# Making the first fifteen row-maximum events of an attention inside the projection stage before it

## The chip, the cores and the metric

The kernel is one program on one core of a Trainium2 chip. The metric is the device time of one execution in microseconds (us), taken as the median of three runs; lower is better. The trace is one further execution, recorded by the hardware profiler.

## The reference, cut to what matters

Two transformer layers run over one sequence of 2048 tokens of width 512. The change lies in the second layer, between its projections and its causal attention of 16 heads of 32 with a window of 1024:

```python
qkv = einsum('bnh,hm->bnm', x, w_qkv); q, k, v = split(qkv, 3)   # 16 heads of 32
q, k = rmsnorm(q), rmsnorm(k); q, k = rotary(q), rotary(k)
scores = where(causal & (q_idx - k_idx <= 1024), q @ k.T / sqrt(32), -1e30)
out = softmax(scores) @ v; out = out @ w_out
```

The first layer, the mixture of experts, and the routed block that ends the program are the same before and after.

## The kernel before, in words

Tokens go in 16 tiles of 128 (NT = 16, P = 128). Four tiles make a query block of 512 columns (BT = 4, TB = 512, NB = 4). Heads go in pairs, eight of them. Every product that needs precision is three passes (`mm3`: high by high, high by low, low by high; lines 73 to 75).

**The projection, `stage_qkv` (line 1440).** For each tile t, TensorE (PE) runs, in this order: the queries (12 matmuls of 512 columns), the keys (12), eight transposes of the tile before, and the values of the tile two before (12). ScalarE (ACT) squares the queries and keys out of PSUM (line 1595), takes the root, copies the transposes (1586) and the values (1610) out of PSUM. VectorE (DVE) turns the queries (`turned(t, 0)`, lines 1690 to 1698), takes the means, turns the keys (`turned(t, 1)`), makes the inverses (1681) and subtracts for the low parts (1669). GpSimd (POOL) multiplies (1653). SyncE (SP) issues the stores of each tile's heads (1474, four of 256 KB) and values (1497, 512 KB) to DRAM, and for the first head pair reads back blocks 0 to 2 of queries and keys (`first_pair`, 1491). The values of even tiles use PSUM bank 4, those of odd tiles bank 5. The stage ends with values(13), values(14), the transposes of tile 15, values(15).

**The attention, `stage_attend1` (line 1760).** The engines meet at the stage's start. A unit is one pair and one query block, eight units to a turn of the loop. Before the scores of a unit can be made, the maximum of each query's scores is needed; a list `sequence` holds the events for it: a *chunk* is one matmul of queries by up to 512 keys (line 1991) and one reduction on DVE (2210 where the diagonal is masked, 2213 elsewhere); after a unit's chunks, `negate` (2221 to 2227) puts the negated maxima into `mrow`, and a *rows* event transposes them (1996) and ACT copies them as two extra rows into the queries (2157). Events rotate over three PSUM banks, so PE runs at most three ahead of DVE. `due` says how many events each step owes: 17 before the first scores, 16 more in the first step. Units of block 0 have 10 chunks, of block 1 16, of blocks 2 and 3 24 each; the rows of a unit stand after six chunks of the next.

A step makes scores (2013), exponentials on ACT (2138), causal masks on POOL for diagonal key tiles (`masked`, 2107 and 2108, counted in `cut_done`), and the product with the values (2050), which waits for the mask, and at a pair's first step for the pair's values (`v_in`). All four key tiles of block 0 are diagonal. POOL starts with a wait for all the stores of queries, keys and values (`v_out`, `qk_out`), then makes iotas and fills two rows of the other pair's keys (2113) ahead of its first mask:

```python
for n in range(2):
    pool.wait_ge(G.v_out[n], 16 * NT // 2)
    pool.wait_ge(G.qk_out[n], 64 * NT // 2)
...
pool.memset(raw(k[1][K3:KM, :, :]), 1.0).then_inc(far_ones, 1)
```

At the stage's start SP issues the last value store, ACT the last four head stores; SP then waits for all of them, loads the first pair's values (1839), block 3 of its queries and keys (1861), all of the second pair (1834, 1839), the router's scores to every partition (1865), and weights. DVE ranks those router scores (2249) from the ninth step on, after a wait for their load.

Of the kernel before, what the change touches and what calls it, by code (L numbers as in the profile page):

```python
# [1439 lines left out]
def stage_qkv(nc, G, I, S):  # L1440
# [8 lines left out]
    G.qk_out, G.v_out = qk_out, v_out  # L1449
    with ExitStack() as stack:  # L1450
# [12 lines left out]
        vs = M.sb("vs", [P, 2, H0, 2 * HD])  # L1463
        scores = G.kvb[0:NT, 0, :]
        vbuf = [vs[:, t % 2, :, :] for t in range(NT - 1)] + [t1[:, :, :].rearrange("p k (h d) -> p (k h) d", d=2 * HD)]

# [16 lines left out]
        def _(sp):  # L1483
# [36 lines left out]
        def _(pe):  # L1520
# [27 lines left out]

            def values(t):
# [30 lines left out]
        def _(act):  # L1580
# [23 lines left out]
            def value(t):  # L1604
                act.wait_ge(v_mm, t + 1)
                if t == NT - 1:
                    act.wait_ge(ones_done, 3)
                elif t >= 2:
                    act.wait_ge(v_out[t % 2], 16 * (t // 2))
                act.activation(vbuf[t][:, :, 0:HD], G.ps[4 + t % 2].rearrange("p (h d) -> p h d", h=H0),  # L1610
                               ACT.Copy).then_inc(v_sb, 1)
# [30 lines left out]
            high(NT - 1)  # L1642
            value(NT - 1)
# [19 lines left out]
        def _(dve):  # L1663
# [40 lines left out]

            dve.wait_ge(G.tables, 4)
# [17 lines left out]
class Plan:  # L1723
# [7 lines left out]
    def __init__(self, b):  # L1731
# [12 lines left out]
        self.back = back  # L1744

# [14 lines left out]
def stage_attend1(nc, G, I, S):  # L1760
# [20 lines left out]
    s_mm, p_done, av_mm, a_mm, a_red, m_done, mr_mm, mr_sb, o_sb, kones, link = (G.sem("l1_" + n) for n in (  # L1781
        "s_mm", "p", "av_mm", "a_mm", "a_red", "m", "mr_mm", "mr_sb", "o_sb", "kones", "link"))
# [5 lines left out]
    first_in, far_ones = G.sem("l1_first_in"), G.sem("l1_far_ones")  # L1788
    nm_done, mh_done, cut_done = G.sem("l1_nm"), G.sem("l1_mh"), G.sem("l1_cut")
# [6 lines left out]
    with ExitStack() as stack:  # L1796
        M = Memory(nc, stack, "l1_")
        edges, cutoff, carry = M.sb("edges", [P, BANK + P]), G.stage, M.sb("carry", [P, 4, 1])
        mx, nm = M.sb("mx", [P, 2, BT, 3]), M.sb("nm", [P, 2, BT])
        mrow = M.sb("mrow", [P, BT, 2 * HD], F32R)  # L1800
        M.sb("aligned", [P, 4])
# [25 lines left out]
        def _(sp):  # L1827
# [104 lines left out]
        sequence, late = [], []  # L1932
        for u in range(2 * NB):
            chunks = [(u, "chunk", h, m, c, k0, k1) for h in range(2)
                      for m, (qt, cuts) in enumerate(plans[u % NB].maxima) for c, (k0, k1) in enumerate(cuts)]
            sequence += chunks[:6] + late + chunks[6:]
            late = [(u, "rows", 0)]
        sequence += late
# [20 lines left out]
        def due(i, pos, last):  # L1959
# [12 lines left out]
        def _(pe):  # L1972
# [63 lines left out]
            def values(i, u, j):  # L2036
# [7 lines left out]
                if j == 0:  # L2044
                    wait(pe, o_sb, no)
                    if b == 0:
# [78 lines left out]
        def _(act):  # L2125
            for k in range(2):
                G.last_heads(act, NT - 1, k)
# [62 lines left out]
        def _(dve):  # L2190
            chain = Chain(dve, link)
            dve.memset(edges[:, P:BANK], 0.0)
            dve.memset(mx[:, :, :, :], NEG)
# [86 lines left out]
            for at in due(0, -1, False):  # L2280
                if at[1] == MB:
                    chain.done(dve.tensor_copy(mrow[:, :, :].rearrange("p m n -> p (m n)"), edges[:, P:P + BT * 2 * HD]))
# [816 lines left out]
class Globals:  # L3099
    def __init__(self, nc, stack):  # L3100
# [8 lines left out]
        self.ones = M.sb("ones", [P, P])  # L3109
        self.kvb, self.ksb = M.sb("kvb", [P, NC, P]), M.sb("ksb", [P, NC, P // HD])  # L3110
        self.score = M.sb("score", [P, NT])
# [172 lines left out]
```

## Time and profile before

| | |
|---|---|
| median of 3 runs | 1543.32 us (1541.33 to 1543.69) |
| profiled execution: its time, its span | 1543.52 us, 1541.8 us |
| PE busy, share of the span | 1471.3 us, 95% |
| DVE, ACT, POOL busy | 1029.9, 755.4, 461.0 us |
| granted PE clock, mean | 0.981 |

Times within the trace are us from the span's start. The projection runs from about 633 to 776, the attention from 777. A busy PE is not a PE at its peak, since matmul ends are modelled; a row of the timeline that merges several instructions gives their count as x3, and in square brackets how long the engine was idle before and what released it. PEclk is the granted clock as a share of 2.4 GHz.

### The profile page before, as it was taken

To read this page: it belongs to the slowest core of one execution; us is meant where nothing else is said; L and a number is where in the kernel's file an instruction comes from. 1 tells how busy PE (TensorE), PEld (TensorE's weight loads), DVE (VectorE), ACT (ScalarE), POOL (GpSimd) and SP (SyncE) were. 2 spreads that over 40 slices of the span, in tenths; PEclk is the share of its full clock that TensorE was granted. 3 is DMA by queue.
4 is the path that set the end of the run, shared out by engine and by line. 5 is a ranking of instruction groups with operands and counts; after the bars stand their busy time and mean duration, and the time that the engine had idled before them with its cause. 6 is when DMAs were issued, how large, how long until landed. Compare 5 with 4: busy or idle time off the path is not lost. (4 is left out here: it accounts for less than half of the span.)

```text
span 1541.8 us, 23547 instructions
## 1 busy us (share of the span) xinstructions
PE 1471.3 (95%) x6981; PEld 1062.9 (69%) x6981; DVE 1029.9 (67%) x2939; ACT 755.4 (49%) x1282; POOL 461.0 (30%) x691
## 2 busy tenths in 40 slices
PE   6999999999998999999989999999999998898998
PEld 4778788888776788788855555555555545687776
DVE  5453666666657656887767886665668974578592
ACT  5623556556564544433325555555555562235561
POOL 0000677777610112323221212221212213054062
PEclk9999999999999999999969999999999999999999
DMA  5001222211110334366797405314134017744021
GB/s 185 1 1 70 95 76 75 112 75 75 55 48 7 130 110 125 121 193 197 193 236 282 110 19 120 74 55 120 35 92 120 13 62 208 247 171 155 22 89 14
DMA packets 107124, 161.53 MB, mean 105 GB/s; under 512 B 12352, under 2 KB 63696, under 8 KB 100624
## 3 DMA queue, kind: packets, MB, share of 16 engines
q1 hardware_dynamic: 101868, 153.64, 32.6%
q10 hardware_dynamic: 4516, 5.38, 1.0%
q0 software_dynamic: 640, 1.31, 0.4%
q8 instruction: 46, 0.75, 0.2%
q14 instruction: 54, 0.44, 0.1%
HBM read 117.44 MB, written 42.87 MB: 104 GB/s over the span
## 5 line engine op out<-in xcount | busy, mean ns | idle before, releaser
L2138 ACT ACTIVATE l_pt<-banks 128x1024 f32<-128x1024 f32 (+3 forms) x288 | 218.6, 811 | 140.2 <-PE banks L2013 138.3
L2210 DVE CUSTOM_DVE_ANT_0 stage<-banks,l_edges 128x384 f32<-128x384 f32 (+3 forms) x384 | 201.7, 542 | 73.1 <-issue 71.8
L2050 PE MATMUL banks<-l_pt,l_v 128*64 128x512 f32 (+3 forms) x1152 | 222.0, 507 | 2.0 <-POOL l_pt L2108 2.0
L718 POOL TENSOR_TENSOR ex_hl<-ex_h,ex_hh 128x512 fp32r<-128x512 f32 x128 | 165.6, 1301 | 81.1 <-ACT ex_hh L686 81.0
L2107 POOL TENSOR_TENSOR l_turn<-l_before 128x2 f32<-128x2 f32 x192 | 38.6, 201 | 385.0 <-ACT l_pt L2138 375.4
L751 DVE SCALAR_TENSOR_TENSOR ex_rw<-banks,ex_wb 128x512 f32<-128x512 f32 x128 | 88.3, 691 | 78.9 <-PE banks L75 78.8
L2213 DVE TENSOR_REDUCE l_mx<-banks 128x1 f32<-128x384 f32 (+1 forms) x208 | 113.1, 544 | 39.9 <-PE banks L1991 39.2
L2050 PEld LDWEIGHTS banks<-l_pt,l_v 128*64 128x64 f32 x1152 | 69.3, 138 | 91.4 <-issue 68.2
L686 ACT ACTIVATE ex_hh<-ex_h 128x512 fp32r<-128x512 f32 x128 | 80.9, 632 | 103.6 <-DVE ex_h L759 103.4
L73 PE MATMUL banks<-ex_xlh,ex_wh 128*128 128x512 f32 x256 | 101.7, 397 | 2.0 <-DVE ex_rw L751 2.0
L74 PE MATMUL banks<-ex_xll,ex_wh 128*128 128x512 f32 x256 | 99.8, 390 | 0.0
L75 PE MATMUL banks<-ex_xlh,ex_wl 128*128 128x512 f32 x256 | 99.7, 389 | 0.0
L1991 PE MATMUL banks<-k,q 96*128 96x384 f32 (+3 forms) x296 | 93.2, 406 | 5.7 <-DVE l_mx L2210 2.8
L1991 PEld LDWEIGHTS banks<-k,q 96*128 96x128 f32 x296 | 53.4, 201 | 55.6 <-DVE l_mx L2210 23.3
L759 DVE TENSOR_TENSOR ex_h<-banks,ex_t 128x512 f32<-128x512 f32 x128 | 88.4, 691 | 1.1 <-PE banks L75 0.7
L1991 PE MATMUL banks<-l_k,l_q 96*128 96x384 f32 (+3 forms) x296 | 85.9, 375 | 0.4
L1991 PEld LDWEIGHTS banks<-l_k,l_q 96*128 96x128 f32 x296 | 49.0, 187 | 49.3 <-DVE l_mx L2210 20.0
L680 ACT ACTIVATE ex_t<-ex_rw 128x512 f32<-128x512 f32 x128 | 78.9, 617 | 1.4 <-DVE ex_rw L751 1.4
L2108 POOL TENSOR_SCALAR_AFFINE_SELECT l_pt<-l_pt 128x256 f32<-128x256 f32 x192 | 79.5, 414 | 0.2
L712 POOL TENSOR_TENSOR ex_wl<-ex_ws,ex_wh 128x768 fp32r<-128x768 f32 x16 | 29.7, 1854 | 148.5 <-ACT ex_wh L674 148.5
L2013 PE MATMUL banks<-q,k 98*128 98x512 f32 (+3 forms) x288 | 69.0, 359 | 1.5 <-ACT q L2157 1.3
L1166 POOL TENSOR_TENSOR o_xr<-o_xr,o_ob 128x512 f32<-128x512 f32 x16 | 22.4, 1401 | 159.5 <-DMA o_xr<-x_in 159.5
(454 smaller groups left out, 3496.9 us busy)
## 6 DMA issues: line engine op xcount, KB each, us to landing
ex_wb<-gates_by_expert SPq DMA_DIRECT2D x16, 1024.0 KB, 4.6
l_v<-layer_v SPq DMA_DIRECT2D x8, 1024.0 KB, 16.9
layer_qk<-qkv_yh SPq DMA_DIRECT2D x30, 256.0 KB, 3.2
layer_qk<-qkv_yl SPq DMA_DIRECT2D x30, 256.0 KB, 3.6
layer_v<-qkv_vs SPq DMA_DIRECT2D x15, 512.0 KB, 5.0
ex_ws<-ew_in SPq DMA_DIRECT2D x16, 384.0 KB, 5.0
l_q<-layer_qk SPq DMA_DIRECT2D x12, 512.0 KB, 7.7
l_k<-layer_qk SPq DMA_DIRECT2D x12, 512.0 KB, 13.3
```

The costliest lines, as they stand in the source:

```text
L73: pe.matmul(out, ah, bh, start=start and n == 0, stop=False, **kw)
L74: pe.matmul(out, ah, bl, start=False, stop=False, **kw)
L75: last = pe.matmul(out, al, bh, start=False, stop=stop and end, **kw)
L686: act.activation(hh[:, k % RING, :], h[:, k % RING, :], ACT.Copy).then_inc(hh_done, 1)
L718: pool.tensor_tensor(hl[:, k % RING, :], h[:, k % RING, :], raw(hh[:, k % RING, :]), ALU.subtract).then_inc(hl_done, 1)
L751: dve.scalar_tensor_tensor(rw[:, k % 2, :], gate[k % 2][:, :], 0.0, wb[:, par, b * TB:(b + 1) * TB], ALU.max, ALU.mult).then_inc(rw_done, 1)
L759: dve.tensor_tensor(h[:, k % RING, :], up[k % 2][:, :], tt[:, k % 2, :], ALU.mult).then_inc(h_done, 1)
L1991: pe.matmul(out, q[par][0:K3, h, qt * P:(qt + 1) * P], k[par][0:K3, h, k0 * P:k1 * P], start=True, stop=True).then_inc(a_mm, 1)
L2050: last = pe.matmul(bank[h * 2 * HD:(h + 1) * 2 * HD, (qa - b * BT) * P:(qz + 1 - b * BT) * P], v[par][:, kt, h, :], pt[:, step_part(b, j), ...
L2138: act.activation(pt[:, step_part(b, j), :, 0:width], G.banks[:, 2 * slot:2 * slot + 2, 0:width], ACT.Exp, scale=scale).then_inc(p_done, 1)
L2210: dve.tensor_tensor_reduce(cutoff[:, n % 4, 0:width], G.ps[5 + n % MB][:, 0:width], masked, 1.0, NEG, ALU.add, ALU.max, mx[:, h, m, c:c + ...
L2213: dve.reduce_max(mx[:, h, m, c:c + 1], G.ps[5 + n % MB][:, 0:width], axis=AX).then_inc(a_red, 1)
```

## The change

1. Events 0 to 14 of `sequence` (ten chunks of unit 0, four of unit 1, and the rows of unit 0) are made in the projection, two to a tile for tiles 8 to 14 and the rows event at tile 15. PE makes the first after the tile's queries, the second after its keys; DVE reduces the first after `turned(t, 0)`, the second after `inverses(t)`. All use one PSUM bank, 5, and each event waits until the one before it is reduced (`a_red`). The values of every tile but tile 1 use bank 4. In the attention these 15 events are left out, so 2 of the 17 remain ahead of the first scores.
2. For unit 0 alone the rows event stands after four chunks of the next unit, not six.
3. `first_pair(b)` is issued at tiles 4, 8 and 12, one tile sooner.
4. At the attention's start SP loads the first half of the first pair's values, then issues the last value store and the four head stores that ACT issued, then the second half of the values once all value stores are in.
5. ACT starts with one small exponential. A mask tile is made on DVE at tile 7; the small tiles of the maxima lie in a space that both stages hold.

```diff
@@ stage_qkv, SyncE
-                if t % BT == 1 and t > BT:
+                if t % BT == 0 and t > 0:
                     first_pair(t // BT - 1)
@@ stage_qkv, TensorE
+            def maximum(n):
+                u, kind, h = sequence[n][:3]
+                bank = G.ps[MAXIMA]
+                if kind == "chunk":
+                    _, _, _, m, c, k0, k1 = sequence[n]
+                    if n == 0:
+                        pe.wait_ge(v_sb, 2)
+                    if h == 0 and m == 0 and c == 0:
+                        pe.wait_ge(first_in, 96 * (u + 1))
+                    wait(pe, a_red, n)
+                    qt = u * BT + m
+                    pe.matmul(bank[:, 0:(k1 - k0) * P], G.q0[0:3 * HD, h, qt * P:(qt + 1) * P], G.k0[0:3 * HD, h, k0 * P:k1 * P],
+                              start=True, stop=True).then_inc(a_mm, 1)
+                else:
+                    pe.wait_ge(a_red, n)
+                    pe.wait_ge(m_done, 1)
...
             def values(t):
-                wait(pe, v_sb, t - 1)
+                wait(pe, v_sb, t if t >= 3 else t - 1)
...
-                    product(t, "v", 4 + t % 2).then_inc(v_mm, 1)
+                    product(t, "v", value_bank(t)).then_inc(v_mm, 1)
...
             for t in range(3, NT):
                 queries(t)
+                maxima(t, 0)
                 keys(t)
+                maxima(t, 1)
                 transposes(t - 1)
@@ stage_qkv, ScalarE
             high(NT - 1)
+            act.wait_ge(mr_mm, 1)
+            for h in range(2):
+                act.activation(G.q0[3 * HD:3 * HD + 2, h, 0:TB], G.ps[MAXIMA][h * HD:h * HD + 2, :], ACT.Copy).then_inc(mr_sb, 1)
             value(NT - 1)
@@ stage_qkv, VectorE
             for t in range(1, NT):
+                if t == BEGIN - 1:
+                    masks()
                 turned(t, 0)
+                maxima(t, 0)
                 means(t)
                 turned(t, 1)
                 inverses(t)
+                maxima(t, 1)
                 low(t - 1)
@@ maxima_order (the list `sequence`)
+        behind = 4 if u == 1 else 6
+        sequence += chunks[:behind] + late + chunks[behind:]
@@ stage_attend1, SyncE
+            for n in range(2):
+                sp.wait_ge(G.v_out[n], 16 * NT // 4)
+            sp.dma_start(v[0][:, 0:NT // 2, :, :], S.v[0, :, 0:NT // 2, :].rearrange("p t (h n) -> p t h n", h=2)
+                         ).then_inc(v_first, 16)
             G.last_values(sp)
             for n in range(2):
+                G.last_heads(sp, NT - 1, n)
+            for n in range(2):
+                sp.wait_ge(G.v_out[n], 16 * NT // 2)
+            sp.dma_start(v[0][:, NT // 2:NT, :, :], S.v[0, :, NT // 2:NT, :].rearrange("p t (h n) -> p t h n", h=2)
+                         ).then_inc(v_in[0], 16)
+            for n in range(2):
                 sp.wait_ge(G.qk_out[n], 64 * NT // 2)
-                sp.wait_ge(G.v_out[n], 16 * NT // 2)
-            load_values(0, 0)
@@ stage_attend1, the events of a step
                 if n < SEQ:
-                    yield i, n
+                    if n >= G.MADE or not isinstance(i, int) or i > 0:
+                        yield i, n
@@ stage_attend1, TensorE, values(i, u, j) at j == 0
-                    if b == 0:
+                    first = par == 0 and isinstance(i, int) and i == 0
+                    if b == 0 and first:
+                        pe.wait_ge(v_first, 16)
+                    elif b == (2 if first else 0):
                         pe.wait_ge(v_in[par], (i + 1) * 16)
@@ stage_attend1, ScalarE
-            for k in range(2):
-                G.last_heads(act, NT - 1, k)
+            act.activation(G.ksb[:, 0, 0:1], G.ident[:, 0:1], ACT.Exp)
             act.wait_ge(kones, 1)
```

## Rows read from the trace of the kernel before

**Rows 1.** Windows of 20 us: busy time (instructions) of each engine, granted clock, DMA share, GB/s.
```profile
740.00:760.00 20.00, 20.00 (x97) 16.50 (x96) 15.19 (x30) 6.71 (x15) 4.12 (x4) 1.00 0.64 193
...
780.00:800.00 20.00, 17.87 (x46) 10.65 (x46) 14.37 (x67) 5.05 (x7) 6.69 (x14) 0.51 0.85 229
800.00:820.00 20.00, 18.76 (x67) 10.42 (x64) 11.54 (x57) 7.37 (x9) 1.10 (x4) 0.72 1.01 306
```

**Rows 2.** Timeline of one projection tile: start, us, engine, line, operation, idle before.
```profile
717.27 0.40 PE L75 MATMUL banks<-qw,xTl 128*128 128x512 f32 x1
...
718.34 0.69 DVE L1690 TENSOR_TENSOR qkv_t<-banks,tables 128x512 f32<-128x512 f32 x1 [1.62 <-ACT qkv_sq L1595]
...
719.73 0.69 DVE L1698 TENSOR_TENSOR qkv_t<-qkv_t 128x512 f32<-128x512 f32 x1
...
720.25 1.04 PE L1536 MATMUL banks<-ident,qkv_y 128*128 128x128 f32 x8
```

**Rows 3.** Timeline of the projection's end, values of tiles 13, 14 and 15.
```profile
769.82 0.39 PE L73 MATMUL banks<-wql,xTh 128*128 128x512 f32 x1
...
770.02 0.60 ACT L1610 ACTIVATE qkv_vs<-banks 128x512 f32<-128x512 f32 x1 [0.33 <-PE banks L75]
...
772.75 0.60 ACT L1610 ACTIVATE qkv_vs<-banks 128x512 f32<-128x512 f32 x1 [2.13 <-PE banks L75]
...
773.34 0.47 PE L73 MATMUL banks<-wql,xTh 128*128 128x512 f32 x1
...
775.96 0.39 PE L75 MATMUL banks<-wql,xTl 128*128 128x512 f32 x1
```

**Rows 4.** Timeline of the attention's head, PE and DVE.
```profile
777.29 0.64 PE L1991 MATMUL banks<-k,q 96*128 96x128 f32 x3 [0.94 <-PEq L1450]
...
778.11 0.29 DVE L2210 CUSTOM_DVE_ANT_0 stage<-banks,l_edges 128x128 f32<-128x128 f32 x1
...
778.33 0.42 DVE L2210 CUSTOM_DVE_ANT_0 stage<-banks,l_edges 128x256 f32<-128x256 f32 x1
...
778.68 0.55 DVE L2210 CUSTOM_DVE_ANT_0 stage<-banks,l_edges 128x384 f32<-128x384 f32 x1
...
786.71 1.86 PE L2013 MATMUL banks<-q,k 98*128 98x512 f32 x4 [1.35 <-ACT q L2157]
...
797.48 3.25 PE L2050 MATMUL banks<-l_pt,l_v 128*64 128x512 f32 x8
...
823.79 0.79 PE L1991 MATMUL banks<-k,q 96*128 96x384 f32 x3
```

**Rows 5.** Timeline of the attention's head, last store and POOL.
```profile
780.40 1.37 ACTq L1474 DMA_DIRECT2D layer_qk<-qkv_yl  x1
...
787.31 0.20 POOL L2091 MEMSET l_before<- 128x128 f32 x1 [14.00 <-DMA layer_qk<-qkv_yl]
...
788.41 3.51 POOL L2113 MEMSET l_k<- 2x4096 f32 x1
...
792.15 0.42 POOL L2108 TENSOR_SCALAR_AFFINE_SELECT l_pt<-l_pt 128x256 f32<-128x256 f32 x1
```

**Rows 6.** Windows of 2 us in the attention's head.
```profile
774.00:776.00 2.00, 2.00 (x11) 1.58 (x9) 1.16 (x2) 0.33 (x1) 0.00 (x0) 1.00 1.15 342
...
784.00:786.00 2.00, 1.36 (x6) 0.79 (x5) 1.68 (x8) 0.54 (x1) 0.00 (x0) 0.50 0.89 272
786.00:788.00 2.00, 1.29 (x3) 1.10 (x4) 0.00 (x0) 1.95 (x4) 0.68 (x4) 0.50 0.03 9
...
814.00:816.00 2.00, 2.00 (x9) 0.53 (x6) 0.25 (x2) 0.00 (x0) 0.00 (x0) 0.85 0.97 401
```

**Rows 7.** Router scores: issue on SP, size and us to landing, first use on DVE.
```profile
795.64 0.52 SPq L1865 DMA_DIRECT2D out_o<-layer_scores  x1
...
out_o<-layer_scores SPq DMA_DIRECT2D x1, 1024.0 KB, 20.8
...
820.00 0.75 DVE L2249 TENSOR_SCALAR_CACHE_REDUCE l_junk<-out_o,score 128x512 bf16<-128x512 f32 x1
```

More of the change, by code:

```diff
@@ L1449, in stage_qkv @@
     G.qk_out, G.v_out = qk_out, v_out
+    G.maxima_sems = [G.lasting_sem("l1_" + n) for n in ("a_mm", "a_red", "nm", "mh", "m", "mr_mm", "mr_sb")]
+    a_mm, a_red, nm_done, mh_done, m_done, mr_mm, mr_sb = G.maxima_sems
+    mask_done = G.sem("qkv_mask")
+    plans = [Plan(b) for b in range(NB)]
+    sequence = maxima_order(plans)
+    BEGIN = 8
+    G.MADE = 2 * (NT - 1 - BEGIN) + 1
+    assert sequence[G.MADE - 1] == (0, "rows", 0)
+    made = [(t, n) for n in range(G.MADE) for t in [BEGIN + n // 2]]
+    MAXIMA = 5
     with ExitStack() as stack:
@@ L1547, in keys, with maxima @@
                 product(t, "k", 2 * (t % 2) + 1).then_inc(k_mm, 1)
+            def maximum(n):
[14 more added lines that the diff above has]
+                    pe.wait_ge(m_done, 1)
+                    for m in range(BT):
+                        last = pe.matmul(bank[0:HD + 2, m * P:(m + 1) * P], G.mrow[:, m, 0:HD + 2], G.identr[:, :],
+                                         start=True, stop=True)
+                    last.then_inc(mr_mm, 1)
+            def maxima(t, k):
+                for n in [n for at, n in made if at == t][k:k + 1]:
+                    maximum(n)
             def values(t):
-                wait(pe, v_sb, t - 1)
+                wait(pe, v_sb, t if t >= 3 else t - 1)
                 if t == 0:
@@ L1703, in value_low, with reduce, negate, masks @@
                 dve.tensor_tensor(G.wqh[:, part], G.vraw[:, c, :], raw(G.wql[:, part]), ALU.subtract).then_inc(vwl_done, 1)
+            def reduce(n):
+                u, kind, h = sequence[n][:3]
+                if kind == "rows":
+                    return
+                _, _, _, m, c, k0, k1 = sequence[n]
+                width = (k1 - k0) * P
+                dve.wait_ge(a_mm, n + 1)
+                if k1 == u * BT + m + 1:
+                    dve.memset(G.carry[:, n % 4, :], 0.0)
+                    dve.tensor_tensor_reduce(G.stage[:, n % 4, 0:width], G.ps[MAXIMA][:, 0:width], mask[:, BANK - width:BANK],
+                                             1.0, NEG, ALU.add, ALU.max, G.mx[:, h, m, c:c + 1]).then_inc(a_red, 1)
+                else:
+                    dve.reduce_max(G.mx[:, h, m, c:c + 1], G.ps[MAXIMA][:, 0:width], axis=AX).then_inc(a_red, 1)
+                if n + 1 == plans[0].chunks:
+                    negate()
+            def negate():
+                dve.wait_ge(a_red, plans[0].chunks)
+                dve.tensor_reduce(G.nm[:, :, :], G.mx[:, :, :, 0:max(len(c) for _, c in plans[0].maxima)], AX, ALU.max,
+                                  negate=True).then_inc(nm_done, 1)
+                dve.wait_ge(nm_done, 1)
+                rows = G.mrow[:, :, :].rearrange("p m (h n) -> p h m n", h=2)
+                dve.tensor_copy(rows[:, :, :, 0:1], G.nm[:, :, :].unsqueeze(3)).then_inc(mh_done, 1)
+                dve.wait_ge(mh_done, 1)
+                dve.tensor_tensor(rows[:, :, :, 1:2], G.nm[:, :, :].unsqueeze(3), raw(rows[:, :, :, 0:1]),
+                                  ALU.subtract).then_inc(m_done, 1)
+            def masks():
+                dve.memset(mask[:, 0:BANK - P], 0.0)
+                dve.memset(G.mx[:, :, :, :], NEG)
+                dve.tensor_copy(mask[:, BANK - P:BANK], G.lower[:, :]).then_inc(mask_done, 1)
+                dve.wait_ge(mask_done, 1)
+                dve.tensor_copy(G.mrow[:, :, :].rearrange("p m n -> p (m n)"), mask[:, 0:BT * 2 * HD]).then_inc(mask_done, 1)
+                dve.wait_ge(mask_done, 2)
+            def maxima(t, k):
+                for n in [n for at, n in made if at == t][k:k + 1]:
+                    reduce(n)
             dve.wait_ge(G.tables, 4)
@@ L1744, in __init__, with maxima_order @@
         self.back = back
+def maxima_order(plans):
+    sequence, late = [], []
+    for u in range(2 * NB):
+        chunks = [(u, "chunk", h, m, c, k0, k1) for h in range(2)
+                  for m, (qt, cuts) in enumerate(plans[u % NB].maxima) for c, (k0, k1) in enumerate(cuts)]
+        behind = 4 if u == 1 else 6
+        sequence += chunks[:behind] + late + chunks[behind:]
+        late = [(u, "rows", 0)]
+    return sequence + late
 def sums_of(dram, b0, b1):
@@ L1927, in stage_attend1 @@
         assert all(len(p.keys) % 2 == 0 for p in plans) and KEYS % PR == 0
[L1932 to L1938, printed above, removed]
+        sequence = maxima_order(plans)
         SEQ = len(sequence)
@@ L2280, in _ @@
             for at in due(0, -1, False):
-                if at[1] == MB:
-                    chain.done(dve.tensor_copy(mrow[:, :, :].rearrange("p m n -> p (m n)"), edges[:, P:P + BT * 2 * HD]))
                 reduce(*at)
```

25 lines of the change are left out of this document (15 added, 10 removed).

## The prediction

> **What bounds the kernel now.** I read the page first: PE is busy for 95% of the span, and the chain that ended last is PE's in most of its pieces, so a stage is worth what PE loses in it. Then windows of 20 us around the edit [rows 1]. The projection, shown by 740 to 760, is the densest stretch: PE is busy 20.00 of 20.00 at clock 1.00. Whatever is put on PE there lengthens the stage by its full cost, and whatever PE waits for there does too. The windows after it are the opposite: from 780 to 800 the granted clock is 0.51, from 800 to 820 it is 0.72, with PE nominally busy. That is the attention's head, and the change moves work from the one to the other.
>
> The timeline of the head shows what it is made of. The projection's last matmul ends at 775.96 + 0.39 = 776.35 [rows 3]; I call this E. The first maxima start at 777.29, the first scores only at 786.71, after a wait for ACT's copy of the maxima, and the first product with the values at 797.48 [rows 4], which is E + 21.1. Between scores and values PE makes 16 events, paced by DVE's reductions. What else could hold that product? Its operands are masked by POOL. POOL waits until 787.31 for the last store to land, fills two rows of keys from 788.41 for 3.51 us, and ends its first mask at 792.15 + 0.42 = 792.57 [rows 5], E + 16.2. So in the old order POOL was 4.9 us early. This is the wait that takes over if the maxima leave the head.
>
> **The change, part by part.** First, what the projection pays. The fifteen events are fourteen matmuls of queries by 128 to 384 keys and one rows event. Three matmuls of 384 columns take 0.79 us with a single one near 0.39, so they follow one another at (0.79 - 0.39) / 2 = 0.20 us [rows 4]. With narrower ones among them I take 0.16 us for an event that waits for nothing. Seven stand after the queries; their predecessor was reduced after the previous tile's inverses, some microseconds earlier, so they cost 7 x 0.16 = 1.1 us.
>
> The seven behind the keys are another matter. Each waits until its predecessor is reduced, and DVE reduces that one only after `turned(t, 0)`. In the tile shown, the last query matmul starts at 717.27, DVE starts turning at 718.34 and ends at 719.73 + 0.69 = 720.42, while PE has finished issuing the keys and starts the transposes at 720.25 [rows 2]. With the first event in between, PE arrives at 720.41. DVE, which has just become free, still needs 0.29, 0.42 or 0.55 us for a reduction of 128, 256 or 384 columns [rows 4]. The first events of the seven tiles are one of 128, four of 256 and two of 384. After the release PE has a weight load that nothing covers, and the matmul itself: together 0.2 to 0.4, taken as 0.3. One such event thus costs 0.01 + 0.29 + 0.3 = 0.60 once, 0.73 four times and 0.86 twice: 5.2 us. Behind the waiting event stand the transposes and the values, and the next tile's queries; nothing in the tile lets PE catch up, because it had no idle time to give [rows 1]. DVE itself has room: it sat idle 1.62 us before turning [rows 2], and its two extra reductions take at most 1.1.
>
> The rows event at tile 15, four narrow matmuls, is 0.3. The single value bank costs at the end, where values(14) follows values(13) directly: values(14) started at 769.82, and ACT finished copying values(13) at 770.02 + 0.60 = 770.62 [rows 3]. With the semaphore and the uncovered weight load PE starts near 770.85, 1.0 us late. Between values(14) and values(15) lie the transposes; the copy ended at 772.75 + 0.60 = 773.35 and values(15) started at 773.34, so 0.25 us there. In sum the projection grows by 1.1 + 5.2 + 0.3 + 1.0 + 0.25 = 7.9 us. From below, if the reductions never held PE: 14 x 0.16 + 0.3 + 1.25 = 3.8. From above, with 0.4 after each release, 0.2 for each other event and another 0.3 per tile for DVE running late: 1.4 + 5.9 + 2.1 + 1.6 = 11.
>
> Second, what the head gives back. Two events instead of 17 precede the scores, and they start about E' + 1.4 (E' is the new end of the projection; 0.94 until the first event as before, and two events of 0.2) instead of E + 10.4. The same 16 events follow, at the old pace of 797.48 - 786.71 = 10.8 us [rows 4], so PE is at the product by E' + 12.2. The first half of the values, issued ahead of everything, is 512 KB on engines that moved 272 to 342 GB/s [rows 6], under 2 us of transfer, and is no bound. The masks are: POOL's code is untouched, its wait for all the stores stands, and 5.3 us pass from its release to its first mask [rows 5]. With the stores landing at the old distance, the product starts at E' + 16.3, and the head is shorter by 21.1 - 16.3 = 4.8 us, not by the 9 us that the scores gain. What is late next is POOL, and PE idles some 4 us in front of it.
>
> Do the stores land at the old distance? The last was issued by ACT at 780.40 and POOL was released at 787.31 [rows 5]; the DMA engines were at a share of 1.15 at 774 to 776, still at 0.89 until 786, and at 0.03 after [rows 6]. So it is bytes that end the stores, not issue time. SP's issue order puts 512 KB of values ahead of them (1.5 to 1.9 us at these rates), but since the projection's last products stretch by 1.25 us, the stores of tiles 13 and 14 have that much more time. I take no change, with 2.0 later and 1.2 earlier as bounds: a gain of 2.8 to 6.0.
>
> The Trainium skill (DMA: Bandwidth & Descriptors, section Issuing engines are not separate DMA queues) says that transfers from several issuing engines share the same DMA engines and that spreading them saves only issue time. By that rule the move from ACT to SP is worth no more than ACT's issue time; by the row on the DMA share, which agrees, nothing in the sum changes.
>
> A second limit stands behind the masks. The router's scores were issued at 795.64 and landed 20.8 us later, at 816.4; DVE first read them at 820.00 [rows 7], E + 43.7. With 4.8 us gained DVE wants them at E' + 38.9. Their load stood at E + 40.1; half the first pair's values now goes ahead of that batch, 512 KB or 1.3 to 1.9 us less, so they land near E' + 38.5. Even a head without masks could hardly gain more than 5 us before DVE, and with it the PE, stops for them. I charge nothing, and 1.5 us as the bound.
>
> The rest is costed at nothing. The pair's blocks are wanted from tile 8 on and are issued at tile 4, as far ahead as needed; without that cover PE would wait for a load in a stage that has no idle time. The mask at tile 7 hides in DVE's idle time; without it, at most a microsecond. The early exponential puts ACT's table switch where ACT waits for scores; the masks cover it anyway.
>
> The sum: 1543.5 + 7.9 - 4.8 = 1546.6 us. The profiled execution lies 0.2 above the median of the runs, so this is 3.3 over that median, just about 0.2%, which is what a measurement of this kernel can tell from no change.
>
> **The rivals.** *The reductions don't hold PE* (14%): the projection grows by 3.8, the time is 1542.5. For it: matmul ends are modelled, and a few tenths decide. Against it: DVE's order is fixed, and 720.42 against 720.25 are starts of real instructions.
>
> *The clock comes back sooner* (14%), the one on the other side. Half-clock time from 800 to 820 is 20 x (1 - 0.72) / 0.5 = 11.2 us; the clock was granted again at 814 to 816 (mean 0.85) [rows 1, 6]. If the shorter head left the clock at its upper level from the first product on, up to 11.2 / 2 = 5.6 us of dense PE time would go, and the time is 1546.6 - 5.6 = 1541.0. It decides from 3 us on, which is where the whole loss is repaid. For it: fewer sparse maxima lie ahead of the dense products. Against it: PE now idles some 4 us right before them. The Trainium skill (TensorE: Matmul & The Clock Gate, section Why this matters for your kernels) wants no idle gaps of PE between bursts; by that rule the new gap keeps the clock at its lower level, and nothing is gained here. The trace agrees as far as it goes: PE sparse from 777, clock 0.50, which is the lower level of 1.2 GHz, at 784 to 788 [rows 6].
>
> *The stores land late* (8%): 512 KB ahead of them cost 2 us, the router's scores as much again: 1546.6 + 3.5 = 1550.
>
> *Masks and scores come early* (6%): then PE's own pace holds, the product starts at E' + 12.2, the gain is 8.9 and the time 1543.5 + 7.9 - 8.9 = 1542.5. It would need stores that land 4 us sooner, and the DMA share speaks against it.
>
> **How the numbers follow.** The forecast has 58%, its own range 1544 to 1549; its middle lies at the bound of 0.2%, so 35 of these points are slower and 23 the same. Of the first rival 11 points are the same and 3 faster, of the clock 9 faster and 5 the same, of the late stores all 8 slower, of the last 3 and 3. Faster 15%, same 42%, slower 43%. The range, 1541.5 to 1550, takes in the clock's case nearly whole and the late stores.
>
> **What the profile after would show.** Tiles 8 to 14 longer than those before them by 0.8 to 0.9, with PE waiting for `a_red` behind the keys; 1.0 us of waiting before values(14); first scores 1 to 2 us after the stage's start; PE idle before line 2050's successor, released by POOL; POOL released by the last store some 11 us after E'. Wrong would make it: tiles that grow by only 0.3, a product released by anything but POOL, or a clock that stays at 1.00 from the first product on.

## The result, and the profile after

The changed kernel takes 1546.85 us (median of 20 executions, 1543.83 to 1549.25), the kernel before 1543.05 in the same comparison (1538.13 to 1545.82): a ratio of 1.0027, with a 95% interval of 1.0019 to 1.0036. The loss is 3.8 us; 3.3 over the median were forecast (3.1 by the working, which starts from the profiled execution). The profiled execution took 1545.79 us, its span is 1544.1.

One tile of the projection in the changed kernel's timeline answers to [rows 2]. Line 1575 is the event's matmul, 1759 its reduction, 1551 the transposes.

```profile
717.36 0.28 PE L1575 MATMUL banks<-k,q 96*128 96x256 f32 x1
...
719.58 0.69 DVE L1743 TENSOR_TENSOR qkv_t<-qkv_t 128x512 f32<-128x512 f32 x1
...
720.20 0.42 DVE L1759 CUSTOM_DVE_ANT_0 stage<-banks,qkv_mask 128x256 f32<-128x256 f32 x1
...
720.68 0.33 PE L1575 MATMUL banks<-k,q 96*128 96x128 f32 x1 [0.30 <-DVE l_mx L1759]
...
720.84 1.06 PE L1551 MATMUL banks<-ident,qkv_y 128*128 128x128 f32 x8
...
727.31 0.28 PE L1575 MATMUL banks<-k,q 96*128 96x256 f32 x1
```

The first event is issued at 717.36 and finished by 717.64, but DVE is turning the queries until 720.27 and starts its reduction only at 720.20 (the two rows overlap a little). So the second event, behind the keys, stands until 720.68, and the transposes behind it start 0.7 us later than in [rows 2], counted from the last query matmul (720.84 - 717.13 against 720.25 - 717.27). From one tile's first event to the next are 727.31 - 717.36 = 9.95 us; a tile before took 9.18 or 9.19 from one squaring of the queries to the next. From tile 8's squaring to tile 15's the change takes 70.04 us and the kernel before 64.30: the seven tiles grew by 5.7 us together.

The waits of the projection, grouped (engine, tile and line that waited, what ended the wait: us, times, longest), show that it is so in every tile: seven releases by the two kinds of reduction, and one by ACT's copy of values(13).

```profile
PEld banks L1575 <- DVE l_mx L1759: 2.8, 4, 0.8
PEld banks L1575 <- DVE l_mx L1762: 2.2, 3, 0.8
PEld banks L73 <- ACT qkv_vs L1652: 1.1, 1, 1.1
```

The projection's end and the attention's head in the same timeline, PE and POOL, answer to [rows 3 to 5].

```profile
774.98 0.50 PE L73 MATMUL banks<-wql,xTh 128*128 128x512 f32 x1 [0.69 <-ACT qkv_vs L1652]
...
781.33 0.39 PE L75 MATMUL banks<-wql,xTl 128*128 128x512 f32 x1
782.66 0.65 PE L2092 MATMUL banks<-k,q 96*128 96x384 f32 x2 [0.94 <-PEq L1460]
783.14 0.98 PE L2114 MATMUL banks<-q,k 98*128 98x512 f32 x4
...
791.48 1.65 PE L2092 MATMUL banks<-k,q 96*128 96x384 f32 x3 [0.42 <-DVE l_mx L2312]
798.17 3.25 PE L2154 MATMUL banks<-l_pt,l_v 128*64 128x512 f32 x8 [5.04 <-POOL l_pt L2212]
...
792.85 0.20 POOL L2195 MEMSET l_before<- 128x128 f32 x1 [15.23 <-DMA layer_qk<-qkv_yl]
...
793.96 3.51 POOL L2217 MEMSET l_k<- 2x4096 f32 x1
...
797.70 0.42 POOL L2212 TENSOR_SCALAR_AFFINE_SELECT l_pt<-l_pt 128x256 f32<-128x256 f32 x1
```

The projection ends at E' = 781.33 + 0.39 = 781.72. The scores start 1.4 us later, the sixteen events are done by 793.1, and then PE stands for 5.04 us, released by POOL's mask: POOL got the last store 11.1 us after E', filled its two rows for 3.51 us, and masked. The product starts at E' + 16.45, where it started at E + 21.1 before.

What came after was the second limit that the prediction named, the router's scores, which DVE ranks while PE is at the first pair's second query block. The timeline's rows there: the attention's scores of 256 columns (line 2114), the first use of the router's scores (2351), the rows event (2097) and the next products.

```profile
819.87 0.57 PE L2114 MATMUL banks<-q,k 98*128 98x256 f32 x4
...
820.44 0.74 DVE L2351 TENSOR_SCALAR_CACHE_REDUCE l_junk<-out_o,score 128x512 bf16<-128x512 f32 x1 [0.90 <-DMA out_o<-layer_scores]
...
821.74 0.43 PE L2097 MATMUL banks<-identr,l_mrow 128*34 128x128 f32 x4 [1.30 <-DVE l_mx L2312]
...
822.58 2.92 PE L2154 MATMUL banks<-l_pt,l_v 128*64 128x512 f32 x8
...
827.52 0.87 PE L2154 MATMUL banks<-l_pt,l_v 128*64 128x256 f32 x8
```

And windows of 2 us there (columns as in [rows 1]):

```profile
820.00:822.00 2.00, 0.70 (x9) 0.55 (x7) 1.56 (x6) 0.00 (x0) 0.00 (x0) 1.00 1.02 410
822.00:824.00 2.00, 1.96 (x8) 0.63 (x7) 1.94 (x10) 1.75 (x4) 0.00 (x0) 0.74 1.03 412
824.00:826.00 2.00, 2.00 (x8) 0.81 (x5) 0.59 (x2) 0.30 (x2) 1.10 (x4) 0.50 1.07 436
```

DVE waits 0.90 us for the scores, PE 1.30 us for DVE (0.43 at the same place in the kernel before), and behind that gap the granted clock falls to 0.50, the lower of its two levels (1.2 GHz): eight products take 2.92 us.

To compare kernels without the scatter of whole executions (some 3 us either way) I use a stretch of the one execution that was traced: from the start of ACT's squaring of tile 8's queries (66.5 us after the projection's first product in both kernels) to the group of eight products of 128x256 that follows those eight, a place that every version has. In the timeline of the kernel before:

```profile
699.34 0.60 ACT L1595 ACTIVATE qkv_sq<-banks 128x512 f32<-128x512 f32 x1 [2.20 <-PE banks L75]
...
820.30 0.57 PE L2013 MATMUL banks<-q,k 98*128 98x256 f32 x4
...
822.14 1.72 PE L2050 MATMUL banks<-l_pt,l_v 128*64 128x512 f32 x8
...
825.43 0.87 PE L2050 MATMUL banks<-l_pt,l_v 128*64 128x256 f32 x8
```

That is 126.09 us before and 827.52 - 697.62 = 129.90 after, 3.81 more, as much as the medians differ by. In pieces, before and after: the projection from tile 8 on 77.01 and 84.10 (+7.1), from its end to the first product 21.13 and 16.45 (-4.7), from the first product to the scores of 256 columns 22.82 and 21.70 (-1.1), from these to the last row 5.13 and 7.65 (+2.5).

The last two pieces have to be read apart. The last one took 5.13 to 5.17 us in all the traces of this document but three, those in which DVE waited for the router's scores: 7.65 here, 10.05 in e2 and 11.56 in e10. So the second limit cost 2.5 us in this execution. The piece before it took between 20.9 and 23.1 us over the thirteen traces, in no order of the versions: the old head alone has 22.82 in the kernel before and 21.82 in e6. What differs in it is when the clock comes back for good to its upper level: by windows of 2 us, some 17 us behind the first product in the kernel before, 15 in e6, 14.5 in the change, 13 in e3 and 17.5 in e1. As far as these traces show, that is a matter of the execution and not of the change. A difference of the stretch below some 2 us is therefore not resolved by one trace.

### The profile page after: what moved, and what is told of

The parts are those of the page before. It is cut to its first block and busy times, and to the rows that moved or that the text cites. A ratio compares the mean times of both kernels' runs of the same rounds, so it can differ in the third digit from the quotient of the medians.

```text
span 1544.1 us, 23555 instructions
## 1 busy us (share of the span) xinstructions
PE 1468.6 (95%) x6981; PEld 1058.7 (69%) x6981; DVE 1032.7 (67%) x2941; ACT 755.8 (49%) x1283; POOL 462.4 (30%) x691
## 5 line engine op out<-in xcount | busy, mean ns | idle before, releaser
L2312 DVE CUSTOM_DVE_ANT_0 stage<-banks,l_edges 128x384 f32<-128x384 f32 (+2 forms) x374 | 197.5, 544 | 81.6 <-issue 80.5
L2092 PE MATMUL banks<-k,q 96*128 96x384 f32 (+3 forms) x282 | 87.2, 394 | 4.9 <-DVE l_mx L2312 2.8
L2092 PEld LDWEIGHTS banks<-k,q 96*128 96x128 f32 x282 | 49.0, 195 | 55.6 <-DVE l_mx L2312 22.6
## 6 DMA issues: line engine op xcount, KB each, us to landing
l_k<-layer_qk SPq DMA_DIRECT2D x12, 512.0 KB, 13.4
```

The costliest lines, as they stand in the source:

```text
L2092: pe.matmul(out, q[par][0:K3, h, qt * P:(qt + 1) * P], k[par][0:K3, h, k0 * P:k1 * P], start=True, stop=True).then_inc(a_mm, 1)
L2312: dve.tensor_tensor_reduce(cutoff[:, n % 4, 0:width], G.ps[5 + n % MB][:, 0:width], masked, 1.0, NEG, ALU.add, ALU.max, mx[:, h, m, c:c + ...
```

## The experiments

My theory: three places hold the changed kernel, one behind another. They are the second event of a tile, which waits for its reduction in front of the transposes; POOL's fill of two rows ahead of its masks; and the router's scores, which the gain uncovers. Rivals: the events cost their own matmuls and nothing else; the masks are late because of the stores alone; the clock decides.

The table has every run: its median and that of the kernel before beside it, the ratio with its interval, the first product's distance from the projection's end, and the stretch above less that of the kernel before.

| | us (before) | ratio | product | stretch |
|---|---|---|---|---|
| the change | 1546.85 (1543.05) | 1.0027 [1.0019, 1.0036] | 16.45 | +3.8 |
| e1 second event late | 1542.67 (1543.08) | 0.9994 [0.9986, 1.0003] | 16.9 | -0.8 |
| e2 masks first | 1546.85 (1543.08) | 1.0020 [1.0009, 1.0031] | 12.9 | +3.9 |
| e3 scores first | 1546.30 (1543.08) | 1.0022 [1.0012, 1.0032] | 16.75 | +1.0 |
| e4 all three | 1537.09 (1543.08) | 0.9960 [0.9947, 0.9973] | 12.96 | -6.1 |
| e5 and a bank | 1538.71 (1543.36) | 0.9970 [0.9957, 0.9983] | 13.7 | -6.3 |
| e6 old kernel, both | 1542.50 (1543.36) | 1.0002 [0.9987, 1.0017] | 21.7 | -0.4 |
| e7 all, whole values | 1544.88 (1543.36) | 1.0013 [1.0003, 1.0023] | 19.1 | -0.3 |
| e8 change, whole values | 1546.14 (1543.36) | 1.0016 [1.0007, 1.0025] | 16.6 | +2.7 |
| e9 masks and scores | 1543.29 (1541.73) | 1.0011 [0.9999, 1.0024] | 13.4 | -0.7 |
| e10 late and masks | 1543.43 (1541.73) | 1.0010 [0.9998, 1.0021] | 13.5 | +1.0 |
| e11 all, whole on SP | 1540.50 (1541.73) | 0.9993 [0.9980, 1.0006] | 14.64 | -5.2 |

**The second event behind the transposes.**

```diff
 keys(t)
-maxima(t, 1)
 transposes(t - 1)
+maxima(t, 1)
```

> The changed kernel, with the second event of a tile put on PE behind the transposes, not behind the keys; DVE's order is as it was. Theory (PE is held in the projection by reductions that DVE can't have finished): the 0.8 us of transposes cover the reduction, each of the seven tiles gets shorter by 0.45 to 0.55 us, the projection by 3.1 to 3.8, and since all that follows counts from its end, the time falls by as much, to about 1543.4. Rival (the tiles grow by the matmuls themselves, not by waiting): the time stays within 1 us of 1546.8. Second rival (what the projection saves is lost at the head, because the stores land no sooner): the first product with the values stands later than 16.5 us after the projection's end, and the time falls by less than 1 us.

The projection from tile 8 on fell from 84.10 to 80.19 us, and no wait for a reduction is left in it. In the timeline the transposes now run while DVE reduces, and the event behind them waits for nothing:

```profile
719.61 1.04 PE L1551 MATMUL banks<-ident,qkv_y 128*128 128x128 f32 x8
720.41 0.31 PE L1575 MATMUL banks<-k,q 96*128 96x128 f32 x1
```

The time fell with it, to that of the kernel before. What is left of the growth, 80.19 - 77.01 = 3.2 us, is put down to the events' own matmuls (the seven tiles take 66.16 us, 1.9 more than before) and the values' bank. So the order of two calls was worth 3.9 us of the 7.1, and the rival that the events cost only themselves falls. Of the second rival half came true: the product stands 16.9 us behind the projection's end, 0.5 later, but the time fell all the same. In this execution DVE did not wait for the router's scores, though their load stands where it stood: the piece from the first product to the scores of 256 columns took 23.06 us, so DVE came to them later. That this wait is gone is not shown to be the edit's doing.

**The masks ahead of POOL's fill.**

```diff
-pool.wait_ge(a_red, 2 * MB)
-pool.memset(raw(k[1][K3:KM, :, :]), 1.0).then_inc(far_ones, 1)
-pool.wait_ge(far_ones, 1)
 def body(i, first, last):
     ...
             masked(i, u, j)
+        if first and u == 0:
+            pool.wait_ge(cut_done, cuts_of[0])
+            pool.wait_ge(a_red, 2 * MB)
+            pool.memset(raw(k[1][K3:KM, :, :]), 1.0).then_inc(far_ones, 1)
+            pool.wait_ge(far_ones, 1)
```

> The changed kernel, with POOL's fill of the other pair's two key rows (3.5 us) put behind the first unit's four masks. Theory (two limits stand one behind the other, POOL's masks and the load of the router's scores): the first product starts some 3.5 us sooner, 12.9 us after the projection's end, but DVE then stops for the scores 3 to 4 us longer than the 0.9 us it does now, so the time stays within 1.2 us of 1546.8. Rival (only the masks hold the head): the time falls by 3.5 us, to about 1543.3. Rival (the masks aren't what holds it): the product starts where it did.

The product came 3.5 us sooner, and nothing of it stayed. First the wait that grew (the grouped waits), then the timeline:

```profile
DVE l_junk L2353 <- DMA out_o<-layer_scores: 3.5, 1, 3.5
```

```profile
795.01 3.25 PE L2154 MATMUL banks<-l_pt,l_v 128*64 128x512 f32 x8 [1.49 <-POOL l_pt L2212]
...
822.40 0.55 PE L2097 MATMUL banks<-identr,l_mrow 128*34 128x128 f32 x4 [3.88 <-DVE l_mx L2314]
```

DVE's wait for the scores grew from 0.9 to 3.5 us, somewhat less than the 3 to 4 us expected, and PE's gap from 1.30 to 3.88; the rest went between the first product and the scores of 256 columns (22.94 us against 21.70). The stretch is as long as the change's. And the masks were not late because of the stores alone: with POOL released at E' + 11.1 as before, its own order was worth 3.5 us at the product.

**The router's scores loaded ahead of the second pair.**

```diff
-load(1, 1, True)
 sp.dma_start(sr[:, :], S.score.partition_broadcast(P)).then_inc(sr_in, 16)
+load(1, 1, True)
```

> The changed kernel, with the load of the router's scores issued ahead of the second pair's loads. Theory (DVE's wait for the scores stops PE for 1.3 us, and the gap lets its clock fall for some 4 us more): DVE's wait and PE's gap at 820 are gone, the clock stays at 1.00 there, and the time falls by 1.5 to 2 us, to about 1545.0. Rival (the fall of the clock there has another reason): 1 us at most. Rival (the second pair's loads, now later, are missed): PE waits for them at 835 to 865 and the time rises.

In the trace the wait is gone and the clock stays up, as its windows show against those of the change:

```profile
820.00:822.00 2.00, 1.61 (x9) 0.79 (x11) 1.94 (x10) 1.16 (x2) 0.00 (x0) 1.00 1.00 406
822.00:824.00 2.00, 2.00 (x12) 1.22 (x9) 1.88 (x7) 0.88 (x3) 1.10 (x4) 1.00 1.06 418
824.00:826.00 2.00, 2.00 (x15) 1.33 (x14) 1.75 (x8) 1.86 (x3) 0.55 (x2) 1.00 0.99 397
```

The stretch fell by 2.8 us, 2.5 of it in the last piece (5.14 us), but the median by only 0.55, which by itself fits the rival of "1 us at most", and its interval overlaps the change's. The mechanism is seen; its worth in the whole time isn't resolved by this run. One reason may be that the wait is not in every execution: e1 and e8, with the change's order of loads, show none. The executions that were not traced can't tell. PE's waits after 828 are the same as in the change, so the second pair's loads were not missed.

**All three edits together.**

> The changed kernel with all three: second event behind the transposes, masks first, scores first. Theory: with both limits of the head gone the three add up and the masks now count: 3.5 + 3.5 + 1.7 us less, about 1538, which is below the kernel before by 0.3%. Rival (a third limit of the head, PE's own sparse events at the lower clock, takes over): the sum falls short by 2 us or more, 1540 or above.

```profile
792.44 3.25 PE L2154 MATMUL banks<-l_pt,l_v 128*64 128x512 f32 x8 [1.09 <-POOL l_pt L2212]
...
815.05 0.43 PE L2097 MATMUL banks<-identr,l_mrow 128*34 128x128 f32 x4 [0.45 <-DVE l_mx L2314]
```

1537.09 us, 0.4% under the kernel before and below the change by more. In the timeline POOL holds the product for 1.09 us, and nothing waits for the scores.

**Is it the sum of its parts?** Two further combinations.

> The changed kernel with two edits: the four masks of the first unit ahead of POOL's fill of two rows, and the router's scores loaded ahead of the second pair's queries and keys. The events stay as the change has them. Theory (the wait for the router's scores is what took back the 3.5 us that the masks alone had given in e2_masks_first): the product starts at E' + 13, DVE does not wait for the scores, the granted clock stays at 1.00 from 816 to 828, and the time is 1546.85 - 3.5 - 1.7 = about 1541.7. Rival (the masks give nothing by themselves, and the 5.6 us between e1 and e4 come from elsewhere): 1546.

> The changed kernel with the second event of a tile behind the transposes and the masks first, the load order of the change kept. Theory (masks are worth something only with the scores early): the product starts at E' + 13, DVE then waits some 3 us for the router's scores, and the time is that of e1_second_event_late, 1542 to 1543. Rival (in this kernel the scores are early enough): no wait of DVE at the rank, and 1538 to 1539.

With masks and scores the wait is gone and the stretch is 4.5 us below the change's (5.2 expected); the ratio gives about 2.5. This comparison's kernel before ran at 1541.73, so the ratio, not the median, is to be set beside the change: it stands for some 1544.7, with 1542.9 to 1546.8 as its interval. That is smaller in the time than the theory had it, and the time alone doesn't exclude the rival's 1546; the trace speaks for the theory. With late events and masks but late scores, the theory's picture came out with a larger price (DVE waits 4.49 us, 3 expected). The timeline:

```profile
819.88 0.75 DVE L2353 TENSOR_SCALAR_CACHE_REDUCE l_junk<-out_o,score 128x512 bf16<-128x512 f32 x1 [4.49 <-DMA out_o<-layer_scores]
...
821.17 0.64 PE L2097 MATMUL banks<-identr,l_mrow 128*34 128x128 f32 x4 [4.89 <-DVE l_mx L2314]
...
822.26 3.25 PE L2154 MATMUL banks<-l_pt,l_v 128*64 128x512 f32 x8
```

PE stands 4.89 us and then makes eight products in 3.25 us, all at the lower clock, where e4 took 1.72. From there to e4 only the order of two loads differs, and the stretch falls by 7.2 us, the ratio by 0.5%. So the scores are the limit that decides as soon as the head is shorter. Late events and early scores with the masks left late were not run. The rival that the clock decides holds for this much: some 2 us between single executions, and what follows a gap of PE.

**The same two edits in the kernel before.**

> The kernel before, with masks first and scores first, but all maxima in the attention as they were. Theory (neither limit held the old head, which was made of the maxima themselves): the first product still starts 21 us after the projection's end and the time stays within 1 us of 1543.1. Rival (the gain of the three edits comes from these two and needs no maxima in the projection): the time falls by 3 us or more, to 1540 or below.

The product stays 21.7 us behind the projection and the time where it was: neither the masks nor the scores held the old head. They became limits through the change.

**A second bank for values(14).** In the version with all three edits:

```diff
-return 5 if t == 1 else 4
+return 5 if t in (1, NT - 2) else 4
```

with ACT's copy of the two rows moved between the squares of tile 15, so that bank 5 is free.

> The three edits together, and values(14) in bank 5: ACT copies the two extra rows between the squares of tile 15's queries and keys, so the bank is free again before values(14). Theory (values(14) waits for the copy of values(13) out of the one bank, 0.85 us in the changed kernel): the wait is gone, the projection is 0.8 us shorter and the time lies 0.8 us below that of the three edits, near 1536.3; a difference that these rounds hardly tell from none, so the wait in the trace is what counts. Rival (ACT's two copies there make the squares of tile 15 late, and with them DVE's turning): the transposes of tile 15 come late and nothing is gained.

PE's wait for values(13) is gone, but the timeline shows where it went:

```profile
778.25 0.39 PE L75 MATMUL banks<-wql,xTl 128*128 128x512 f32 x1
...
777.63 2.31 SPq L1512 DMA_DIRECT2D layer_v<-qkv_vs  x2
...
778.67 0.60 ACT L1654 ACTIVATE qkv_t<-banks 128x512 f32<-128x512 f32 x1 [2.06 <-PE banks L75]
...
780.50 0.65 PE L2096 MATMUL banks<-k,q 96*128 96x384 f32 x2 [1.86 <-PEq L1460]
```

PE ends sooner, then stands 1.86 us at the boundary where it stood 0.94 in every other run, and its first event starts 81.04 us after tile 8's squaring, against 81.20 in e4. The engines meet there, and the last at work is SyncE, which issues value stores until 777.63 + 2.31 = 779.94 (ACT is done at 779.27). Nothing is gained: as these rows have it, the issue of the stores stood behind PE's wait.

**The fourth part of the change undone**: the last head stores on ACT, the first pair's values in one load behind all stores; in the version with all three edits, and in the change itself.

> The three edits together, with the fourth part of the change undone: last head stores on ACT, the first pair's values in one load after all the stores. Theory (the halves are worth something only once the masks no longer hold the product): the product waits for the values, which land some 5.5 us after they are issued, at 16 to 17 us after the projection's end and not at 13, and the time rises by 3 to 4 us against the three edits, to about 1540.5. Rival (the halves are worth nothing there either): within 1 us of 1537.1.

> The changed kernel with the same part undone: last head stores on ACT, the values in one load after all the stores. Theory (masks and values come within half a microsecond of each other, and the stores' end is a matter of bytes): the product starts 16.3 to 17 us after the projection's end, POOL is released as before within 1 us, and the time stays within 1 us of 1546.8. Rival (the part is worth its move): the product starts 2 us later or more, and the time rises to 1549.

In e7 the product came 6.1 us later than in e4, and the time lost 7.8, twice what I expected and for another cause. ACT's timeline:

```profile
780.48 0.47 ACTq L1489 DMA_DIRECT2D layer_qk<-qkv_yh  x1
780.99 1.45 ACTq L1489 DMA_DIRECT2D layer_qk<-qkv_yl  x1
782.47 1.38 ACTq L1489 DMA_DIRECT2D layer_qk<-qkv_yh  x1
783.87 1.37 ACTq L1489 DMA_DIRECT2D layer_qk<-qkv_yl  x1
785.27 1.28 ACT L2223 ACT_TABLE_LOAD   x1 [5.07 <-issue]
...
786.68 1.71 ACT L2234 ACTIVATE l_pt<-banks 128x1024 f32<-128x1024 f32 x2
```

and PE's and DVE's in the same run:

```profile
787.74 1.39 PE L2106 MATMUL banks<-q,k 98*128 98x256 f32 x4 [4.88 <-ACT l_pt L2234]
...
797.06 1.64 PE L2084 MATMUL banks<-k,q 96*128 96x384 f32 x3 [2.88 <-DVE l_mx L2305]
798.64 2.75 PE L2143 MATMUL banks<-l_pt,l_v 128*64 128x512 f32 x8
...
792.78 3.51 POOL L2214 MEMSET l_k<- 2x4096 f32 x1
...
793.68 2.63 DVE L2320 CAST l_mrow<-l_nm 128x8 fp32r<-128x8 f32 x1
```

Issuing four stores holds ACT for 4.8 us; its exponentials come late, the banks stay full, and PE stands 4.88 us in the middle of the sixteen events. Then DVE's cast takes 2.63 us where the change has 0.17, and PE stands another 2.88 us for the reduction behind it. In e8 a wait of 4.86 us is there too and costs nothing. With no load ahead of them the stores land sooner and POOL is released at E' + 9.5 (within 1 us of the change's 11.1 was expected), so its first mask is done at 798.98, before PE has ended its events at 800.85: the product starts at 16.6 as in the change, held by PE's own late events and not by the masks. The time is not told from the change's. So no worth of the fourth part shows in this change, and much once the masks no longer cover it.

**The two halves of that part.** The stores on SyncE, the values in one load:

> The version with all three edits, the last head stores still issued by SyncE, but the first pair's values in one load behind all stores. It parts the two halves of what e7_all_whole_values undid. Theory: the stores are all in at E' + 11, the load then takes about 5 us, and the first product starts at about E' + 16 instead of E' + 13, waiting for the values and not for POOL: 1537.1 + 3 = about 1540. Rival (the halved load is worth nothing, all of the 7.8 us between e4 and e7 is ACT's time at issuing stores): 1537.

```profile
785.42 0.20 POOL L2186 MEMSET l_before<- 128x128 f32 x1 [13.29 <-DMA layer_qk<-qkv_yl]
...
790.89 3.25 PE L2145 MATMUL banks<-l_pt,l_v 128*64 128x512 f32 x8 [3.23 <-DMA l_v<-layer_v]
```

The product waits for its values, as expected, but starts at 14.64 and not at 16: without 512 KB ahead of them the stores were in 9.2 us after the projection's end instead of 11. In e7, where ACT issues them, they were in at 9.35, so who issues them doesn't move their landing. At the product the halved load is worth 1.7 us and the stores' place on ACT, the late cast included, the other 4.4 of the 6.1. In the whole time this version lies between e4 and e7; a ratio of 0.9993 would make the halved load worth 5 us, the stretch makes it 1.0. But e11's trace is of its fastest execution (1535.71) and e4's of its slowest (1539.27), so the two stretches flatter e11; the size of the halved load's worth in the whole time stays open.

## Why the prediction was right, point by point

**The projection, +7.9 forecast, +7.1 measured.** Its largest term, 5.2 us for seven second events that wait for their reduction, is what the waits and e1 show; taking the waits away gave back 3.9, and the tile of 9.95 us is 0.76 longer where the working gives 0.73 + 0.16. All fourteen events cost the seven tiles 5.7 us where the working has 1.1 + 5.2 = 6.3. The wait before values(14) was forecast as 1.0: it started 774.98 - 774.13 = 0.85 late, 774.13 being where the 0.23 us pace of the matmuls before it would have put it. The 0.25 before values(15) was hardly there: it starts 0.85 behind the transposes, where the tile before took 0.79.

**The head, -4.8 forecast, -4.7 measured.** Every step of it is in the rows: scores at E' + 1.4, the events done at about E' + 11.4 (12.2 forecast), POOL released at 11.1 as "some 11 us after E'" had it, the product at 16.45 for 16.3. That POOL's own order held it, e2 shows. The first half of the values was no bound, as said. That the stores land at the old distance was two effects that cancel, as the working had them: e8, without the 512 KB ahead, has them in at E' + 9.5, so the load ahead cost 1.6 us and the longer projection had given 1.4 (9.5 against 10.96 before).

**The second limit, charged nothing, cost 2.5 in the traced execution.** The scores did land as late as worked out: DVE first read them at E' + 38.7, against 38.5 forecast for the landing. Two things were off. DVE wanted them at E' + 37.8 (it was free at 819.55), 1.1 us sooner than the 38.9 of the working, because the clock came back sooner behind the first product. And a wait of less than a microsecond cost more than itself: PE's gap of 1.30 us was followed by some 4 us at a clock of 0.74 and 0.50, so the price, 7.65 - 5.13 = 2.5, lies beyond the bound of 1.5 that the text had set. With these terms the sum is 7.1 - 4.7 - 1.1 + 2.5 = 3.8. The forecast of 3.1 has the projection 0.8 too high, this limit 2.5 too low and nothing for the sooner clock; that it came so near is in part luck.

**The costs of nothing.** The stores' move from ACT to SyncE: right for this change, as far as e8 resolves it, and only there. The prediction named the cover, the masks, for the early exponential alone; the stores had the same cover. When e4 takes it away, the issue time stands open: e7 and e11 differ by 4.4 us at the product, with a late cast of DVE in it. The Trainium skill (DMA: Bandwidth & Descriptors, section Issuing engines are not separate DMA queues) allows such a move the issue time and no more, and calls that time usually small beside the transfer. The landing of the stores agrees (E' + 9.35 and 9.2, whoever issues them); but four stores held ACT for 4.8 us here, which was not small. The mask at tile 7 cost nothing that shows (both kernels take 66.5 us to tile 8), and PE has no wait for the first pair's blocks among its waits in the projection.

**The rivals.** *The reductions don't hold PE*: refuted by the waits and e1. *The clock comes back sooner*: not from the first product on, which runs at 0.50 (3.25 us for its eight matmuls) in every trace but e7's (2.75). It came back for good some 14.5 us behind that product, not 17, which is the 1.1 us above; but e6, with the old head, has 15, so this is not shown to be the change's doing. The reason given, that PE's gap of 5 us keeps the clock down, is not shown either: the kernel before has no gap in front of that product and e4 one of 1.09 us, and both run it at the same clock. *The stores land late*: POOL's release at E' + 11.1 against E + 10.96 refutes it. *Masks and scores come early*: e9 is that case, made by hand. Its head gave 21.1 - 13.4 = 7.7 us, near the 8.9 forecast for it; the rival's 1542.5 over the median of 1543.3 is a ratio of 0.9995, and e9 has 1.0011 [0.9999, 1.0024], a little above it.

## What to carry to other kernels

An event that is put into a dense stage is placed by when its consumer gets to it, not by when its operands are ready: here one call moved behind eight transposes was worth 3.9 us of 7.1. When a stage's head is shortened, list the next two limits with their distances first; here the masks stood 5 us and the scores 0.4 us behind. The masks alone gained nothing (e2), masks and scores together took 4.5 us off the stretch (e9), and with the events moved as well the kernel ran 6 us under the one before (e4). An edit that is worth nothing under a cover has to be costed again once the cover goes.

## What the runs showed of the hardware that was not expected

- A short gap of PE can cost twice. After 1.30 us without work at 820.4 to 821.7, in an otherwise dense stretch, the granted clock went to 0.74 and 0.50 for some 4 us; with a gap of 3.88 us (e2) it went to 0.64 and 0.51, with 4.89 us (e10) to 0.50 for some 7 us. Gaps of 0.42 to 0.45 us at the same place (e1, e3, e4, e9) left it at 1.00. The loss was 2.5 us for 0.9 us more of waiting.
- Four stores of 256 KB in a row took the issuing engine 0.47 us for the first and 1.37 to 1.45 us for each of the next (ACT in e7; SyncE took 0.88 to 1.71 for the same stores in the change). What makes the later ones longer no run shows. On ACT that is time in which no exponential ran.
- DVE's cast of 128x8 took 2.63 us in e7, where its median over the attention is 0.17. It ended at 796.31, with POOL's fill of 2x4096, which ran from 792.78 to 796.29. The same met in e6: the cast began at 794.19, took 0.64 us and ended at 794.83, the fill at 794.80. DVE's reductions beside the two fills took their usual time (0.69 us for 512 columns at 793.26 in e6). That fits what the Trainium skill says of the port that DVE and POOL share (SBUF — State Buffer, section SBUF: two separate sides): VectorE and GpSimd share a pair of ports, and an instruction of either that needs it holds it for its whole length while the other blocks. No run here parts that from other causes.
